# An RWKV block with cross-attention on one core: the first states are centred and copied at another place of the order

### What is the reference?

```python
xa = _ln(x, ln1_w, ln1_b)
...
w = jnp.exp(-jnp.exp(time_decay + jnp.tanh(xw @ td_w1) @ td_w2)).reshape(b, l, h, s_)
r, k, v = ...                       # xr @ Wr.T, xk @ Wk.T, xv @ Wv.T
g = jax.nn.silu(xg @ Wg.T)
s0 = state[:, 2:2 + s_].reshape(b, h, s_, s_)
def step(s, rkvw):
    r_t, k_t, v_t, w_t = rkvw
    a = k_t[..., :, None] * v_t[..., None, :]
    out = jnp.einsum('bhi,bhij->bhj', r_t, u * a + s)
    s = a + w_t[..., :, None] * s
    return (s, out)
...
x1 = x + og * g @ Wo.T
xc = _ln(x1, ln2_w, ln2_b)
...
rr = jax.nn.sigmoid(xr2 @ Wfr.T)
kk = jnp.square(jax.nn.relu(xk2 @ Wfk.T))
hid = x1 + rr * (kk @ Wfv.T)
# then attention: q = hid @ Wq, k and v from the context, softmax, Wo, residual, layer norm
```

### What does the change do?

`center_states` moves on VectorE from the end of part one to right behind `next_moments(a + 1)`, the statistics of the next group's input. `first_states(a, 0)` and `(a, 1)` move on ScalarE from before the `qd` activations to right behind `decays` and `value_parts`, ahead of `Relu` and `Square` of the channel mixing. No instruction is added or taken away.

```diff
@@ act, part_one
                     else:
                         value_parts(a)
                         decays(a)
+                    for k in range(2):
+                        first_states(a, k)
                 if c is not None:
                     act.wait_ge(d_mixc, c * 4 + 4)
                     for h in range(2):
@@ act, part_one
                     for h in range(2):
                         act.wait_ge(p_g, a * 2 + h + 1)
                         eng.activation(thg[:, h, :], b(GTB[h]), ACT.Tanh, scale=0.5).then_inc(a_th, 1)
-                    for k in range(2):
-                        first_states(a, k)
                 if c is not None:
                     act.wait_ge(p_s, c * NST)
@@ dve, part_one
                     next_moments(a + 1)
+                    center_states(a)
                 if c is not None:
                     for i in range(2):
                         dve.wait_ge(a_tr, c * 2 + i + 1)
@@ dve, part_one
                         eng.tensor_tensor(uv[:, h, :], b(UB), vT[:, h, :, :].rearrange("p b l -> p (b l)"), MUL).then_inc(d_uv, 1)
-                    center_states(a)
```

### What did one profiled run look like?

The page is one execution under the profiler, slowest core; times in us unless marked ns, Lnnn a source line. Parts: engine busy times, 40 slices in busy tenths (PEclk is TensorE's granted clock), DMA queues, the critical chain, the costliest instruction groups (busy, mean ns, idle before and its releaser), DMA issues.

```text
span 618.9 us, 7090 instructions
## 1 busy us (share of the span) xinstructions
PE 487.2 (79%) x2168; PEld 301.9 (49%) x2168; DVE 411.7 (67%) x764; ACT 230.6 (37%) x405; POOL 244.4 (39%) x256
## 2 busy tenths in 40 slices
PE   1797457799679889899688889799687886578973
PEld 0232004436356566436356655455366664257972
DVE  3446995973389966883499948853799917426741
ACT  3033022345433446065423345172433432365531
POOL 1032552132256640248166630546366610254442
PEclk9979557799988998799899999799789987699986
DMA  9302000101000010002100011012000000000000
GB/s 325 129 1 51 1 5 30 38 1 51 0 1 1 1 57 1 34 19 68 34 2 1 1 56 34 0 41 78 0 0 0 0 17 34 1 34 1 1 2 34
DMA packets 9356, 18.30 MB, mean 30 GB/s; under 512 B 1328, under 2 KB 5744, under 8 KB 9328
## 3 DMA queue, kind: packets, MB, share of 16 engines
q1 hardware_dynamic: 8240, 14.56, 7.2%
q10 hardware_dynamic: 1088, 3.41, 1.5%
HBM read 12.72 MB, written 2.10 MB: 24 GB/s over the span
## 4 chain that ended last, share of the span: by engine, by line
PE 38%; issue 26%; DVE 15%; POOL 15%; ACT 3%; DMA 1%; POOLq 1%; SPq 0%; DVEq 0%; ACTq 0%
PE bank L926 15%; PE bank L936 11%; POOL xm L351 9%; POOL SA L345 4%; DVE SA L696 4%; PE bank L1128 3%; PE bank L1013 2%; PE bank L947 2%; DVE SA L691 2%; PE bank L919 1%; DMA rowt<-rows 1%; PE bank L1121 1%; DVE tj L676 1%; DVE xm L725 1%; ACT qd L585 1%
## 5 line engine op out<-in xcount | busy, mean ns | idle before, releaser
L345 POOL TENSOR_TENSOR SA<-SA,rT 128x512 f32<-128x512 f32 x64 | 81.3, 1271 | 111.8 <-DVE SA L696 111.8
L696 DVE TENSOR_TENSOR_SCAN SA<-wS,SA 128x512 f32<-128x512 f32 x64 | 90.5, 1413 | 2.5
L992 PE MATMUL bank<-kd,qd 128*128 128x256 f32 x256 | 75.3, 421 | 17.7 <-ACT qd L585 12.7
L1013 PE MATMUL bank<-Vd,xm 128*128 128x18 f32 x512 | 67.2, 265 | 27.2 <-DVE On L739 26.8
L464 ACT ACTIVATE xm<-xm 128x512 f32<-128x512 f32 x64 | 40.3, 630 | 124.3 <-POOL xm L351 124.3
L1013 PEld LDWEIGHTS bank<-Vd,xm 128*128 128x128 f32 x512 | 63.9, 195 | 45.6 <-issue 40.9
L351 POOL TENSOR_TENSOR xm<-xm,nmx 128x512 f32<-128x512 f32 x64 | 66.6, 1041 | 36.6 <-DVE nmx L730 35.2
L926 PE MATMUL bank<-xm,Wt 128*128 128x512 f32 (+1 forms) x144 | 67.6, 610 | 2.5 <-DVE tj L676 2.5
L329 POOL TENSOR_TENSOR xm<-tj,xs 128x512 f32<-128x512 f32 x24 | 27.7, 1176 | 104.6 <-DVE tj L676 82.7
L992 PEld LDWEIGHTS bank<-kd,qd 128*128 128x128 f32 x256 | 51.5, 209 | 30.6 <-ACT qd L585 18.1
L725 DVE TENSOR_TENSOR xm<-bank,mt 128x512 f32<-128x512 f32 x64 | 43.0, 673 | 25.8 <-PE bank L992 25.8
(11 more groups left out here) (126 smaller groups left out, 764.1 us busy)
## 6 DMA issues: line engine op xcount, KB each, us to landing
xt<-x SPq DMA_DIRECT2D x5, 512.0 KB, 3.4
ct<-ctxT SPq DMA_DIRECT2D x4, 512.0 KB, 3.2
hid<-x SPq DMA_DIRECT2D x4, 512.0 KB, 3.4
Wt<-wpack ACTq DMA_DIRECT2D x1, 1856.0 KB, 12.3
out<-x SPq DMA_DIRECT2D x3, 512.0 KB, 2.6
Wt<-wpack ACTq DMA_DIRECT2D x1, 1024.0 KB, 7.7
mt<-mask SPq DMA_DIRECT2D x8, 128.0 KB, 2.7
xn<-sx SPq DMA_DIRECT2D x8, 128.0 KB, 3.0
```

Source lines behind the costliest of these rows:

```text
L345: eng.tensor_tensor(at, at, rT[:, (t // Q) % 2, :, :], MUL).then_inc(q_pr, 1)
L696: eng.tensor_tensor_scan(at.rearrange(fl), wS[:, h, :, :].rearrange(fl), at.rearrange(fl), 0.0, MUL, ADD).then_inc(d_sc, 1)
L992: m = mm(bank[SCB[t % 2]][:, 256 * i:256 * i + 256], qd[:, h, bb, 2 * i:2 * i + 2, :].rearrange("p g l -> p (g l)"), kd[:, h, bb, :, :].re ...
L1013: m = mm(bank[OB][:, 18 * i:18 * i + 18], PTs[:, t % 2, 2 * i:2 * i + 2, :].rearrange("p k s -> p (k s)"), Vd[:, bb, 2 * h + i % 2, :, :]. ...
```

### How long did it take before?

| | before |
|---|---|
| median of 3 executions | 620.12 us (620.09 to 620.86) |
| the profiled execution, its time | 620.68 us |
| the profiled execution, its span in the trace | 618.9 us |
| mean granted clock of TensorE | 0.887 of full speed |
| busy share: TensorE, VectorE, ScalarE, GpSimd | 79%, 67%, 37%, 39% |
| steps of recurrence and attention together, by windows | 165 to 222, 306 to 358, 446 to 492 us |

### Did it help?

Faster: a run takes 1.7% less time than it did.

The changed kernel takes 610.43 us (median of 4, 608.95 to 613.58), against 620.49 us (median of 4, 620.09 to 622.08) for the kernel before. The ratio is 0.9834 with a 95% interval of 0.9806 to 0.9862: faster by 1.7%, about 10 us. The profiled execution took 610.55 us, its span is 608.7 us against 618.9.

The account below looks back on a forecast made before the run. The prediction took a serial passage from part one into part two, which sets the end of the 16 steps, as the bound. Saving 3.6 to 4.0 us three times, 11 to 12 us, gave 608.8 us, range 606.5 to 612.5.

Parts of the forecast that it names:

- The step on the early queries: Into part two: `qd` starts at about 430.7 instead of 436.29, all eight end near 436.2; scores wait for `uv` alone.
- The saving of a passage: From part one into part two: maxima begin at 437.7 instead of 441.32, 3.6 us saved, up to 4.0, three times.
- The term that was too long: Scores at the start of part two: start at 435.5, end plus delivery 2.2 us later, at 437.7.
- The standstill of ScalarE in the three later groups: Channel mixing: ScalarE waits until 412.25 for centring; Relu and Square end near 415.1, not 413.31; 2.5 us of slack left.
- The step that missed: the first group: In the first group, which has no queries: nothing was expected from the change.

### Why was the prediction right?

**The main cause.** The kernel became faster because ScalarE no longer waits, right ahead of the eight query activations (0.68 us each), for a centring that hangs on `uv`. Before, the query matmuls ended at 432.39 us, but `qd` started at 436.29, behind the wait, and TensorE's first scores and then VectorE's first maxima waited for it. From the start of `uv` to the first maxima the kernel before needed 7.2 us, the kernel after 3.1, in each of the three passages where attention and recurrence both start: 12.2 us. With the whole change and only `qd` held back by 5.4 us, the passages took 7.1 us again and the kernel 622.47 us, no different from the kernel before (ratio 1.0006, 0.9975 to 1.0038). With the centring left behind `uv`, and only the copies moved behind `qd`, they took 4.2 to 4.3 us and the kernel 615.11 us. With the centring moved up, and the copies left right ahead of `qd`, they took 3.1 us as with the whole change, and the kernel 611.44 us (605.12 to 613.79): the wait mattered, and not the place of the copies.

**The step on the early queries held.** It was said that `qd` would start as soon as the first half of the query matmuls is there, and that the scores would then wait for `uv` alone. In the profile after, `qd` starts at 423.65, 1.98 us after the start of these matmuls, and its first four are done about 1.9 us before `uv` ends at 428.31; the scores start at 428.56. Before the change `qd` had its operands 3.9 us before it started, and stood behind the copies all the same. The Trainium skill, page "TensorE: Matmul & The Clock Gate", part 1, "Architectural detail: the array is 16× 32×32, not 1× 128×128", says that ScalarE's and VectorE's queues are strictly first in, first out. These 3.9 us agree with that.

**The saving of a passage.** 3.6 us was named, up to 4.0 if the scores ran faster; it was 4.05 to 4.09, just above the upper end. The term that was too long is the scores: they were counted with 2.2 us from their start to their delivery, and after a shorter idle of TensorE the four matmuls took 1.10 us instead of 2.08. So the scan of VectorE and no longer the scores ended the passage, and what was saved is the whole idle of about 3.0 us and the 0.9 to 1.0 us of centring and copies. These two don't simply add up. With `qd` held back, taking the centring away was worth 0.1 us of the passage, because VectorE only came earlier to its wait; it was worth its 1.1 us (4.2 to 4.3 against 3.1) only once the scores were early.

**The standstill of ScalarE in the three later groups.** It was said that the early copies would make ScalarE wait 0.6 us for the centring, that Relu and Square of the channel mixing would end 1.8 us later, and that their matmuls would not notice, as 4.3 us lay in between. That held. The centring took 0.25 and 0.29 us. Ahead of the third passage ScalarE was idle for 1.16 us, and the last Square came 1.56 us later, counted against its matmuls; 2.72 us of the distance were left. Ahead of the other two passages 3.2 and 2.7 us were left, and the matmuls followed each other as before the change.

**The step that missed: the first group.** Nothing was expected there, neither gain nor loss. But there is no other group's work in it, and ScalarE reached the moved copies long before the centring. It stood still for 3.10 us, and the parts of `v` and the copies of `k` behind it came late. The timeline of the kernel after shows the stretch:

```profile
49.47 0.37 DVE L647 BATCH_NORM_AGGREGATE mv<-stats 128x2 f32<-128x6 f32 x4
...
50.37 0.41 ACT L457 ACTIVATE SA<-s0t 128x32 f32<-128x32 f32 x2 [3.10 <-DVE s0t L704]
...
51.73 1.06 ACT L438 ACTIVATE kT<-bank 128x512 f32<-128x512 f32 x2
...
52.93 3.67 PE L926 MATMUL bank<-xm,Wt 128*128 128x512 f32 x8 [0.64 <-ACT kT L438]
```

TensorE waited 0.64 us for `kT`, and from the subtraction of the first value part (L829) to the matmuls ahead of `uv` (L1166) the kernel needed 10.06 us instead of 9.18. Of these 0.88 us, 0.52 came back, as the centring was no longer between `uv` and the first scan (2.86 us instead of 3.38): 0.36 us net, too little to move the forecast.

**Where the other 2.0 us went.** The passages gave 12.2 us and the spans differ by 10.2. By the starts of the same instructions, the kernel after is 0.27 us late when the first passage begins, and 1.7 us more are lost between and behind the passages. The largest of these differences lie in stretches with the same instructions in the same order but another granted clock. The windows show three of them: one within the steps behind the first passage, and two at openings, which here means the end of part two and the beginning of the next part one. The kernel before comes first, then the kernel after, over about the same work (columns: us, PE busy, PEld, DVE, ACT, POOL, each with its number of instructions, the granted clock, DMA share, GB/s):

```profile
185.00:194.00 9.00, 9.00 (x49) 5.93 (x48) 8.21 (x15) 3.11 (x7) 5.28 (x5) 0.81 0.00 0
370.00:377.00 7.00, 6.31 (x49) 4.12 (x49) 5.92 (x12) 3.60 (x5) 0.00 (x0) 1.00 0.00 0
497.00:504.00 7.00, 7.00 (x40) 4.03 (x39) 0.86 (x4) 2.80 (x5) 0.30 (x1) 1.00 0.11 32
```

```profile
181.00:190.00 9.00, 8.54 (x54) 5.94 (x52) 8.76 (x16) 3.16 (x7) 5.77 (x5) 1.00 0.00 0
361.00:368.00 7.00, 6.44 (x47) 5.18 (x47) 4.21 (x9) 2.48 (x3) 0.00 (x0) 0.76 0.00 0
485.00:494.00 9.00, 9.00 (x42) 4.99 (x42) 0.86 (x4) 2.80 (x5) 0.47 (x1) 0.81 0.10 30
```

In the steps behind the first passage, between the sixth and the seventh maxima, the kernel after had the full clock and gained 0.65 us; at the last two openings the kernel before had it, and the kernel after lost 1.38 and 1.70 us there. Such stretches fall differently from one profile to the next: from the last maxima to VectorE's next product into `oc` (L795 in both kernels), with the same code, the third occurrence took 21.99 us before, 23.69 after, and 20.41, 21.97 and 22.04 in the kernels with the centring alone moved, the copies behind `qd`, and `qd` held back. That the change itself moved the clock there isn't shown; one profile for each kernel can't tell it from chance. The prediction had no term for it. It forecast 608.8 us, 11.3 us under the kernel before, and 610.43 us was measured. The passages gave 0.9 us more than the forecast, and the 2.0 us lost elsewhere took more than that back. That the passages carry the gain was right; that the time came out within 1.6 us owes something to these two misses having opposite signs, and that is luck.

### What carries over to other kernels?

On an engine that runs in order, look for small instructions which wait for a late result and stand ahead of long ones whose operands are already there: here 0.41 us of copies held 5.4 us of activations, and these held two other engines. The remedy is to move the producer of the late wait ahead, or the small work behind the large; check at every place to which a wait moves what the engine was about to do there, in the first round too, where less other work covers it. And where two things end a wait together, a saving on the earlier one is worth nothing until the later one is gone.

### What did the runs show of the hardware?

TensorE's granted clock repaid the shorter idle. In the third passage before the change, TensorE was idle for 4.79 us, and the four score matmuls then took 2.08 us (0.52 us each) at a granted clock of 0.50. After the change it was idle for 1.35 us, and they took 1.10 us (about half) at 1.00. With `qd` held back the idle was 4.72 us and the four took 2.07 us again. The two levels are 1.2 and 2.4 GHz, and the matmuls at twice the duration ran at the lower one. The Trainium skill, page "TensorE: Matmul & The Clock Gate", part 1, "What's actually happening", says that the throttled state is the default and that activity releases it. The three figures of this passage agree.

Less expected: the clock also fell without a long idle, and not in both kernels at the same work. The four key matmuls near the end of part two took 1.96 us before (from 497.59) and 3.25 us after (from 485.75). What TensorE did just ahead of them was alike to the hundredth. The first window ends with 1.13 us of idle, in the second TensorE is busy throughout, and the third holds most of the four matmuls. Kernel before, then kernel after, with the columns of the windows above:

```profile
494.80:496.70 1.90, 0.77 (x8) 0.56 (x6) 1.69 (x5) 0.13 (x1) 1.71 (x2) 1.00 0.00 0
496.70:498.03 1.33, 1.33 (x9) 1.16 (x10) 0.22 (x2) 0.69 (x2) 0.60 (x1) 1.00 0.62 183
498.13:499.90 1.77, 1.77 (x8) 0.85 (x6) 0.11 (x1) 0.32 (x1) 0.00 (x0) 1.00 0.01 2
```

```profile
482.96:484.86 1.90, 0.77 (x8) 0.56 (x6) 1.69 (x5) 0.13 (x1) 1.70 (x2) 1.00 0.00 0
484.87:486.20 1.33, 1.33 (x9) 1.16 (x10) 0.23 (x2) 0.70 (x2) 0.60 (x1) 1.00 0.61 180
486.30:489.00 2.70, 2.70 (x5) 1.04 (x4) 0.10 (x1) 0.31 (x1) 0.00 (x0) 0.50 0.02 8
```

So the same work behind the same work ran at the full clock in one kernel and at half in the other. What decided it is not shown. Such falls, worth 0.6 to 1.7 us each, are a likely part of why executions of one kernel spread by 2 to 9 us here. Of the 13 executions of the kernel before, the fastest (618.78 us) had a mean granted clock of 0.893, and the three slowest (624.92 to 626.18 us) had 0.875 to 0.878. It does not hold throughout: with the copies behind `qd`, the slowest execution (617.6 us) had 0.895 and the fastest (613.6 us) 0.886. In either case an effect under 1 us is better read from the distances of a timeline than from medians. The mean granted clock of the profiled executions rose from 0.887 to 0.899 with the change.
